# Turned weight blocks stored with neighbouring columns for a column-tiled product

### Which function is being tuned?

```python
# x (2, 512, 128), h_lang (2, 32), Wdd and Wdu (128*128, 32)
dWd = ((h_lang @ Wdd.T + bdd) * DELTA_SCALE).reshape(B, BN, D)
dWu = ((h_lang @ Wdu.T + bdu) * DELTA_SCALE).reshape(B, D, BN)
Wd_b = Wd + dWd
Wu_b = Wu + dWu
down = relu(einsum('bld,bnd->bln', x, Wd_b) + bd)
up = einsum('bln,bdn->bld', down, Wu_b) + bu
return x + up
```

### What does the change do?

The turned piece is stored with q innermost: VectorE writes each turned row's values 32 floats apart, and the product reads runs of 32 neighbouring floats.

```diff
-        hyperT = spare[:, :].rearrange("p (w q r) -> p w q r", w=2, r=C)
+        hyperT = spare[:, :].rearrange("p (w k r q) -> p w k r q", w=2, k=PIECES, r=C)
...
             def hyper_product(w, k):
-                turned = hyperT[:, w, QP * k:QP * (k + 1), :].rearrange("p q (x j) -> p j x q", j=4)
+                turned = hyperT[:, w, k].rearrange("p (x j) q -> p j x q", j=4)
...
             def turn(w, k):
                 dve.wait_ge(ld_hyper[w][k], 16)
-                dve.transpose(hyperT[:, w, QP * k:QP * (k + 1), :].rearrange("p q r -> p (q r)"),
-                              hyper[:, w, QP * C * k:QP * C * (k + 1)]).then_inc(S["hyper_turned"], 1)
+                dve.transpose(hyperT[:, w, k].rearrange("p r q -> p q r"),
+                              hyper[:, w, QP * C * k:QP * C * (k + 1)].rearrange("p (q c) -> p q c", c=C)
+                              ).then_inc(S["hyper_turned"], 1)
```

### What did one profiled run look like?

One profiled execution on the slowest core, in us unless ns is written; L12 is line 12 of the kernel. 1 busy time (PEld: TensorE's weight loads), 2 busy tenths in 40 slices (PEclk: granted clock), 3 DMA queues, 4 the chain that ended last, 5 costly groups with the idle time before them and its releaser, 6 DMA issues.

```text
span 194.2 us, 3682 instructions
## 1 busy us (share of the span) xinstructions
PE 176.4 (91%) x1217; PEld 86.6 (45%) x1217; DVE 147.8 (76%) x274; ACT 135.9 (70%) x304; POOL 57.1 (29%) x153
## 2 busy tenths in 40 slices
PE   0599989999999999999999999999999999999940
PEld 0133756554433245343343434455456756745520
DVE  2794648997667999899999989559845723499984
ACT  3032485989779678888889889676655366688891
POOL 8998100177210111111122011108201041011662
PEclk9999999999999999999999999999999999999995
DMA  5999606795998000000000000000000000000002
GB/s 168 371 389 327 211 36 212 255 238 155 281 244 186 7 3 2 3 2 3 5 2 2 5 2 3 6 2 3 0 0 2 3 0 0 0 0 0 5 0 110
DMA packets 7821, 15.74 MB, mean 81 GB/s; under 512 B 1210, under 2 KB 3194, under 8 KB 7546
## 3 DMA queue, kind: packets, MB, share of 16 engines
q1 hardware_dynamic: 7536, 15.37, 26.1%
q0 software_dynamic: 256, 0.13, 0.3%
q10 hardware_dynamic: 10, 0.00, 0.0%
HBM read 10.68 MB, written 4.72 MB: 79 GB/s over the span
## 4 chain that ended last, share of the span: by engine, by line
PE 75%; DVE 10%; ACT 6%; DMA 3%; issue 3%; POOL 1%; DVEq 0%; POOLq 0%; ACTq 0%
PE bank L774 15%; PE bank L744 13%; PE bank L732 7%; PE bank L1007 7%; PE bank L856 6%; PE bank L545 4%; DMA small_w<-in_L_cond_ffn_beta_w 3%; PE bank L981 3%; DVE maxes L1510 2%; PE bank L755 2%; PE bank L827 2%; PE bank L656 2%; PE bank L634 1%; ACT spare L1145 1%; PE bank L759 1%
## 5 line engine op out<-in xcount | busy, mean ns | idle before, releaser
L1510 DVE TENSOR_REDUCE maxes<-bank 128x2 f32<-128x1024 f32 x64 | 77.0, 1222 | 9.6 <-PE bank L732 9.3
L1289 ACT ACTIVATE probs<-bank 128x512 f32<-128x512 f32 x128 | 68.8, 599 | 14.7 <-PE bank L744 11.6
L744 PE MATMUL bank<-Qst,Kst 64*128 64x512 f32 x128 | 43.8, 465 | 0.0
L732 PE MATMUL bank<-Kst,Qst 64*128 64x512 f32 x128 | 39.7, 450 | 0.9 <-DVE maxes L1510 0.8
L774 PE MATMUL bank<-probs,Vst 128*32 128x256 f32 (+1 forms) x408 | 38.1, 445 | 0.1
L744 PEld LDWEIGHTS bank<-Qst,Kst 64*128 64x128 f32 x128 | 18.9, 183 | 25.2 <-ACT probs L1289 16.6
L416 POOL CAST max_split<-maxes 128x8 fp32r<-128x8 f32 x16 | 3.1, 191 | 56.0 <-DVE maxes L1510 56.0
L732 PEld LDWEIGHTS bank<-Kst,Qst 64*128 64x128 f32 x128 | 16.0, 184 | 6.3 <-DVE maxes L1510 5.2
L424 POOL COPY Vst<-spare 128x36 f32<-128x36 f32 x32 | 6.6, 220 | 30.3 <-PE bank L774 30.3
L774 PEld LDWEIGHTS bank<-probs,Vst 128*32 128x32 f32 x408 | 8.1, 107 | 15.7 <-ACT probs L1289 8.9
L1007 PE MATMUL bank<-up_T,hT 128*128 128x512 f32 x32 | 14.9, 599 | 0.0
(11 more groups left out here) (209 smaller groups left out, 270.6 us busy)
## 6 DMA issues: line engine op xcount, KB each, us to landing
hyper<-in_L_cond_Wdd SPq DMA_DIRECT2D x4, 512.0 KB, 5.8
hyper<-in_L_cond_Wdu SPq DMA_DIRECT2D x4, 512.0 KB, 9.2
kept_rows<-Qst SPq DMA_DIRECT2D x8, 256.0 KB, 3.7
kept_rows<-hyper SPq DMA_DIRECT2D x8, 256.0 KB, 3.2
Qst<-kept_rows SPq DMA_DIRECT2D x2, 512.0 KB, 8.3
Kst<-kept_rows SPq DMA_DIRECT2D x2, 512.0 KB, 9.3
Qst<-kept_rows SPq DMA_DIRECT2D x2, 320.0 KB, 4.3
Kst<-kept_rows SPq DMA_DIRECT2D x2, 320.0 KB, 6.1
```

The lines of the kernel that those rows point to most:

```text
L732: mm = pe.matmul(S_BUF[n % 2][:, i * L:(i + 1) * L], Qst[at:at + SEP, pair, t * P:(t + 1) * P], Kst[at:at + SEP, pair, :], start=True, sto ...
L744: pe.matmul(ring_bank(key), Kst[at:at + SEP, pair, c * P:(c + 1) * P], Qst[at:at + SEP, pair, :], start=True, stop=True).then_inc(S["ring_ ...
L1289: act.activation(probs[:, c % 2, j, :], ring_bank(("e", g, c, j)), ACT.Exp, scale=ATTN_SCALE).then_inc(S["ring_done"], 1)
L1510: dve.tensor_reduce(maxes[:, pair % 2, :, t], S_BUF[n % 2][:, :].rearrange("p (q k) -> p q k", k=L), AX_X, ALU.max).then_inc(S["s_maxed"], 1)
```

### What were the times without the change?

| | |
|---|---|
| time, median of 3 runs | 196.06 us (195.77 to 196.57) |
| profiled execution: its time, its span | 196.07 us, 194.2 us |
| TensorE busy | 176.4 us (91% of the span) |
| VectorE busy | 147.8 us (76%) |
| ScalarE busy | 135.9 us (70%) |
| GpSimd busy | 57.1 us (29%) |
| granted TensorE clock, every stretch looked at from 0 to 44 us | 1.00 |

### What did the forecast say?

The prediction took TensorE's backlog of hypernetwork products between 10 and 20 us as the bound. Shorter products would take about 2.5 us off the path, nine tenths of it (2.3 us) arriving: 193.8 us, range 192.6 to 196.8.

### Faster or slower?

The edit cost 0.88% of the run time.

The changed kernel takes 197.91 us (197.78 to 198.10) against 196.07 us: a ratio of 1.0088, 95% interval 1.0071 to 1.0105. It is 1.84 us slower. The profiled execution took 198.10 us, with a span of 196.3 us.

The account below looks back on a forecast made before the run.

Parts of the forecast that it names:

- The product's side, which was to bring 2.3 us: TensorE's hypernetwork products reading neighbouring columns: about 2.5 us off the path, 2.3 us of it at the kernel's end.
- TensorE's backlog of products sets the end of this stage: Between 10 and 20 us: TensorE's queued products end at 19.81 us, though VectorE turned the last block at 16.46 us.
- Reading neighbours makes the product shorter, 0.75 instead of 1.25 us: TensorE's hypernetwork products: eight records each, at 93 ns instead of 156 ns; the last ends at about 17.3 us.
- the four column groups that share the array: Rival on TensorE: products never limited by spacing but by these groups; time stays near 196 us; no separate chance given.
- The yardstick: The attention's value products on TensorE: 128 by 32 weights, at least 256 neighbouring columns, 408 records, 93 ns each.
- The rate of TensorE stays as it was: Not stated in the prediction, which applied 93 ns per record to TensorE's products before 20 us without a rate change.
- The turn still takes 1.25 us: VectorE's turns, from 5.05 us: writes 128 bytes apart cost nothing extra, so the last turn still ends at about 16.5 us.
- the weak one: VectorE's turns: only PSUM reads at 128 bytes were seen without loss, 128 elements in 0.24 us; no such write.
- a doubled turn: Rival on VectorE: turns of about 2.4 us, last product near 25.0, kernel about 201 us; slower overall had chance 0.23.
- one slowed by half: Rival on VectorE: a turn slowed by half leaves the time near 196 us; within half a per cent had chance 0.15.
- Nine tenths of what the stage gains reaches the end: After the last product, through evacuation, transposes and first layer: of about 2.5 us saved, 2.3 us arrives at the end.

### Why was the prediction wrong?

Two steps failed: that a turn would keep its 1.25 us, and that TensorE's rate would stay as it was. The main cause of the 1.84 us is that VectorE's turn became slower. With each float of a row written 128 bytes from the last, one turn of 1024 floats takes 1.95 us instead of 1.25, and the last of the eight turns ends at 19.76 instead of 16.46 us. With the scattered writes alone, the product reading as before, the kernel took 197.82 us, about the same as with the whole change (197.91); without them, with only the product reading neighbours, it took 196.52 us, which can't be told from the 196.21 us of the kernel before. (Beside these runs the kernel before took 196.07, 196.21 or 196.58 us; each difference is against the time measured beside it.) The product's side, which was to bring 2.3 us, brought nothing on balance: TensorE, with shorter products, stayed at half rate until about 21 us in the changed kernel.

Point by point:

- *TensorE's backlog of products sets the end of this stage.* Right for the kernel before. With plain writes, neighbouring reads and TensorE kept at full rate by extra transposes, the stage ended 1.82 us sooner and the kernel took 195.25 instead of 196.58 us.
- *Reading neighbours makes the product shorter, 0.75 instead of 1.25 us.* The direction was right and the gain larger: at full rate it takes 0.57 us, so the spacing had limited it and not the four column groups that share the array. The yardstick, 93 ns for a record of the attention's value products, was too long for this, since part of those records run over 512 columns. But in the changed kernel most products took 0.94 to 1.08 us, because of the next point.
- *The rate of TensorE stays as it was.* The prediction took this for granted, and this step failed. Eight transposes that the change doesn't touch took 1.90 us instead of 1.02. With only the product reading neighbours they took 1.97 us in the traced run, and the expected gain was missing; with 48 useless transposes added ahead of and between the products the same kernel gained 1.33 us. The Trainium skill's page "TensorE: Matmul & The Clock Gate" (Part 1, the clock gate) says that the array runs at 1.2 GHz until recent work brings it to 2.4 GHz. The traces agree in direction: 1.90 to 1.02 is nearly the ratio of the two levels, and 56 useless transposes ahead of and between the products brought TensorE to the higher one and the changed kernel from 1.84 to 0.82 us over the kernel before. One stretch doesn't fit, and the measurement decides: in the changed kernel TensorE was busy without a break from 12.47 us on and still at half rate at 20 us.
- *The turn still takes 1.25 us.* This was the step that moved the result to the other side. The prediction called it the weak one and priced a doubled turn at 201 us and one slowed by half at 196 us, no change. The eight turns had 14.7 us of busy time instead of 10.0, slowed by half, and yet the kernel took 197.91. The missing 1.9 us has two parts. The first is a slip in that price: counted as the doubled turn was, eight turns of 1.875 us from 5.05 us end at 20.05, and the last product of 0.75 us at 20.8, which is 1.0 us later than 19.81 and gives about 197.0 us, not 196. With TensorE at full rate the slow turns left 197.03 us. The other part, about 1.0 us, is the half rate, which the prediction had left out: the last turn ended at 19.76 us, but TensorE, still at earlier products and transposes, ended the last product only at about 21.9 us.
- *Nine tenths of what the stage gains reaches the end, since the released weight loads start earlier as well.* Where the stage did end 1.82 us sooner, 1.33 us arrived by the medians, and 0.9 us by the two traced runs (195.19 against 196.07 us). The load of the hidden weights was issued 1.8 us earlier, but landed at 23.97 us, and TensorE waited 1.25 us for it. Why it took 5.5 us, where the loads into this buffer took 3.0 to 4.1 us in the kernel before, was not tried.

On the writes: the Trainium skill's page "Advanced Engine Details and Errata" (section "SBUF Cachelines") says that SBUF has lines of 16 bytes and that going to another line at each access costs. The runs agree for this write: single floats 128 bytes apart took 1.95 us per turn, runs of four floats, 16 bytes, 1.25 us, as much as a plain write. TensorE's reads agree in direction: a product that read floats 16 bytes apart, so each from another line, took 1.0 us at full rate, one that read neighbours 0.57, one at 128 bytes 1.15 to 1.25.

The two costs don't add up, since each hides behind the other. Against the changed kernel, taking away the scattered writes alone gained 1.5 us, keeping TensorE at full rate alone 1.0, both together 3.2 (from 1.84 over the kernel before to 1.33 under). In the same way the scattered writes alone cost 1.61 us with the old, longer product behind the last turn (1.33 us), and 0.82 us with the shorter one at full rate (0.64 us).

What stays open is what exactly brings TensorE to full rate. In the kernel before it was there at 9.55 us, after 2.64 us of unbroken products; in the changed kernel it was not there at 20 us. Gaps alone don't decide it: with the scattered writes alone the waits for the first products were nearly those of the changed kernel (4.75, 0.60 and 0.31 against 4.62, 0.71 and 0.34 us), and TensorE was at full rate at 14 us.

### What carries over to other kernels?

A layout that suits the reader has to be paid by the writer: look up both sides' durations, and if only one of them has a row at the new spacing, the other decides the forecast. And count a rival's price as carefully as the forecast: here the slower turn was foreseen, but priced 1 us too low. Before counting on shorter work on TensorE early in a kernel, allow for a lower rate: here shorter products came with a longer time at half rate. Compare the duration of an unchanged operation in both traces before explaining anything else. A gain in front of a load that waits for the same moment is worth only what that load lets through: 1.33 of 1.82 us here.

### What did the runs show of the hardware?

- A stream transpose on VectorE of 128 x 1024 floats takes 1.25 us with plain writes, 1.25 us with writes in runs of 16 bytes, and 1.95 us with single floats 128 bytes apart.
- VectorE read PSUM 128 bytes apart with little or no loss (128 elements in 0.24 us, where an add that reads neighbours took 0.22), while a turn that writes SBUF at that spacing took 1.95 instead of 1.25: the read gave no measure of the write.
- Four column groups over 256 moving floats each take 0.57 us at full rate with neighbours and 1.15 to 1.25 us at 128 bytes. At half rate they take about 1.0 and 1.3 us: the product at 128 bytes hardly depends on the rate.
- In the changed kernel TensorE ran at about half rate from its first product at 7 us until about 21 us while the granted clock of every stretch reads 1.00; only the durations of equal operations (1.90 against 1.02 us) tell it.
